# A two-layer graph network with two expert stages on one core: a one-hot matrix moves to ScalarE, one loop body grows from 3 steps to 12, and the opening is reordered

## The chip, the core and the metric

The kernel runs on one core of a Trainium2 chip. A core has five engines with instruction streams of their own: TensorE (PE, with a separate row PEld for its weight loads), VectorE (DVE), ScalarE (ACT), GpSimd (POOL) and SyncE (SP, which here only issues DMAs). They meet through semaphores that the program counts by hand. The metric is the device time of one execution in microseconds.

## The reference, cut to what matters

There are 3125 nodes with 256 features and 50000 edges, sorted by destination. Four residual stages follow each other, each on the layer-normed `x`:

```python
x = x + L0_gnn(norm(x), ...)   # hyperbolic graph layer, edges weighted, summed by one end
x = x + L0_ffn(norm(x), ...)   # shared MLP plus 4 experts, top 2
x = x + L1_gnn(norm(x), ...)   # 4-head graph attention, softmax over the edges of a node
x = x + L1_ffn(norm(x), ...)   # 32 experts, each row goes to its best one
```

Both graph layers gather a row of a table for one end of each edge, compute a coefficient from it and from the row of the other end, and add the weighted rows up by node. In the kernel the adding up is a matrix product: a one-hot matrix (edge by node of its block) times the gathered rows. Building that one-hot matrix for the second graph layer is one of the operations that the change moves.

## The kernel before, in words

Nodes are cut into 25 blocks of 125 (`BN`, `NB`). The edges, grouped by block, are cut into items of 512, and there is room for 124 items; those behind the last real one read padding. All engines run the same list of steps.

**The opening.** POOL builds constant tables with masks and `affine_select`, among them `of_block` (121 x 2 x 25 x 125, bfloat16), and signals `tables_built` when all are there. DVE computes the block of every edge (`block_masks`, L1342 to L1351), copies the edges into `pay` (`payloads`), makes prefix sums and the list of items, norms the rows, and in `positions` (L1426) makes the place of every edge; `pos_ready` and `items_ready` follow. PE's `ranks` multiplies by `of_block`. ACT squares the rows and writes them to the table `table_gnn0` (L1109). SP waits for `pos_ready`, stores `pay` to `edges_by_dst` as a whole when the edges are already in order, waits for that store, waits for `items_ready` and then loads items. DVE splits the rows into three bfloat16 parts (L1711, L1715, L1717) that PE reads as `parts0`.

**The first edge phase** has 62 steps (`NH`) of two items. In each, POOL gathers 8 x 128 rows (`gather0`, L616) into one of three slots of `far0`; a slot is free again when `sum_mm` says that PE's sums (L793) of three steps before are done. ACT makes the one-hot matrix `hot_e0` with 8 Abs and one Relu (`own_nodes0`, L1116 and L1119). DVE is a chain of some 60 small operations with 8 dot products among them (L1520) and ends in `hot_w` (L1599), which PE's sums read. `edge_steps` writes step 0, a loop of 19 turns with 3 steps in its body, and 4 more steps behind the loop, for PE, ACT and DVE alike. SP and POOL have loops of their own.

**Between the phases** DVE, ACT and PE work on the dense parts while POOL scatters the edges by source (`scatter(1)`, 400 calls); the second phase begins when both are done.

**The second edge phase** has 31 steps (`NH1`) of four items, in `edge_steps1` with 6 steps in a body. In step n, DVE takes the maxima by node (`own_tops`), adds sums of step n-1, and in `weigh` makes the one-hot matrix `hot_e` in one operation (L1644), passes on `far_parts` of step n+1 (L1638, `ad_ready`), and reduces PE's `own_scores` (L803, signal `edge_mm`) to attention logits; ACT takes their exponential and scales the gathered rows (`messages`, L1166), with four `pens` (L1150) among them. PE then turns `ad` (L815), does the rest of the sums of step n-1 (L757), and the scores of step n+1 (L837, L841), which DVE's `tops` (L1665) read.

Of the kernel before, what the change touches and what calls it, by code (L numbers as in the profile page):

```python
# [93 lines left out]
TURNS0 = (NH - 4) // 3  # L94
# [17 lines left out]
def edge_steps(engine, body, *counts):  # L112

    body(0, 0, lambda k: k // 3, NH - 1)
    with engine.Fori(0, TURNS0) as it:
        for c, per in counts:
            c.enter(it, per)
        for u in range(1, 4):  # L120
            body(it * 3 + u, u % 3, lambda k, u=u: it + (u + k) // 3, 4)
    for c, per in counts:
        c.leave(TURNS0, per)
    for n in range(1 + 3 * TURNS0, NH):
        body(n, n % 3, lambda k, n=n: (n + k) // 3, NH - 1 - n)
# [23 lines left out]
def gnn_moe_kernel(nc, x, src, dst, edge_weight, g0_w, g0_b, sW1, sb1, sW2, sb2, sW3, sb3, eW1, eb1, eW2, eb2,  # L149
# [9 lines left out]
    with ctx:  # L159
# [54 lines left out]
        def cut_tmp(n, dt=F32):  # L214
            v = tmp_all[0:KEYS, prep_at[0]:prep_at[0] + n]
            prep_at[0] += n
            assert prep_at[0] <= NB * D - D
            return v if dt is F32 else v.bitcast(dt)

        of_block = cut_tmp(NB * EP, BF16).rearrange("p (w h n) -> p w h n", w=2, h=NB)  # L220
        spread = tmp_all[0:EP, prep_at[0]:prep_at[0] + 106].bitcast(BF16)
# [52 lines left out]
        hot_e = [cut(T1 * BN).rearrange("p (j n) -> p j n", n=BN) for _ in range(2)]  # L274
        pen = [cut(T1 * 64, BN, BF16) for i in range(2)]
# [35 lines left out]
        def cut_acc(n, parts=128):  # L311
# [47 lines left out]
                 "dve_step hot_ready tables_built totals_mm base_ready base_mm ge_ready items_mm ranks_ready part0_ready squared rank_mm rank_free pos_ready items_ready staged_0 staged_1 "  # L359
# [5 lines left out]
                 "sel_ready ad_ready local1_ready turn1_mm turn1_read hot1_ready own_ready sum1_mm sum1_read "  # L365
# [22 lines left out]
        def _(sp):  # L388
# [97 lines left out]
            sp.wait_ge(S["pos_ready"], 1)  # L486
# [6 lines left out]
            with sp.Else():  # L493
                scatter_staging(0)
# [38 lines left out]
        def _(pool):  # L533
# [37 lines left out]
            pool.memset(own_key, 0.0)  # L571
            step(pool.memset(of_block, 0.0))
# [8 lines left out]
            for k in range(2):  # L581
                for off in range(2):
                    step(pool.affine_select(out=of_block[:, k, :, :], in_=of_block[:, k, :, :], compare_op=ALU.not_equal,
                                            fill=1.0, base=-64 * k - 32 * off, pattern=[[-1, NB], [0, EP]],
                                            channel_multiplier=1))
# [104 lines left out]
        def _(pe):  # L690
# [36 lines left out]
            def ranks():  # L727

                pe.wait_ge(S["ranks_ready"], 1)
                for v in range(2 * NB):  # L730
                    which, h = v % 2, v // 2
                    if v >= 4:
                        pe.wait_ge(S["rank_free"], v - 3)
                    pe.matmul(bank[v % 4][0:EP, 0:EC], before[:, :], hot_all[:, which, h, :], start=True, stop=False)
                    pe.matmul(bank[v % 4][0:EP, 0:EC], of_block[:, which, h, :], seen_parts, start=False, stop=True)\
                        .then_inc(S["rank_mm"], 1)
# [313 lines left out]
            turn0(0, 0)  # L1050
            pe.wait_ge(S["parts_ready"], 1)
            near_rows(0, 0, FIRST_ROWS, first=True)
            turn0(1, 1)
# [29 lines left out]
        def _(act):  # L1083
# [11 lines left out]

            act.wait_ge(S["w_turned"], 1)
# [64 lines left out]

            def messages(slot, tiles):
                for j in tiles:
                    for h in range(H):
                        part = far1[slot % 3][:, j, h * C1:(h + 1) * C1]
                        last = act.activation(part, part, ACT.Copy, scale=ad[slot % 2][:, j, h:h + 1])  # L1166
                return last

            def edges1(n, slot, lap, left):
# [21 lines left out]
                if left >= 2:  # L1191
                    pens(later, 3, u + 5, 1 - par)

# [32 lines left out]
            near_norms(0, 0, range(5))  # L1226
            serve(lambda: act.activation(ball2[:, 3:4], ball2[:, 1:2], ACT.Tanh))
            act.wait_ge(S["hot_e_ready"], 1)
            own_nodes0(1, 1)
            hot_copies0(1, 1)  # L1230
            near_norms(0, 0, range(5, T))
            near_norms(1, 1, range(5))
            edge_steps(act, edges0, (asked, 3))
# [23 lines left out]
            for n in range(2):  # L1257
                local_copy(n, 1 + 5 * n, (1 + 5 * n) % 2)
                for q in range(IPH1):
                    pens(n, q, 2 + 5 * n + q, (2 + 5 * n + q) % 2)  # L1260
            edge_steps1(act, edges1, (asked, 12))
# [14 lines left out]
        def _(dve):  # L1276
# [54 lines left out]
            dve.wait_ge(S["consts"], 1)  # L1331
            dve.wait_ge(S["edges_loaded"], 80)
# [30 lines left out]
            def payloads():  # L1363
# [6 lines left out]
                dve.tensor_copy(pay[1][:, :, 1], key[1])  # L1370
# [270 lines left out]
            def weigh(n, slot, lap, left, meanwhile):  # L1641

                far, w = far1[slot % 3], ad[slot % 2]
                tt(hot_e[slot % 2], iota_row[:, :].unsqueeze(1).to_broadcast([128, T1, BN]),  # L1644
                   local1[slot % 3].unsqueeze(2).to_broadcast([128, T1, BN]), ALU.is_equal).then_inc(S["hot1_ready"], 1)
# [72 lines left out]
            dve.wait_ge(S["parts_ready"], 1)  # L1718
            do(dve.memset(rest, 0.0))
            ball_of_bias()  # L1720
            for j in range(T):
                dot(0, 0, 16 * T, j)
            edge_steps(dve, edges0, (own, 3 * STEPS0), (asked, 3))
# [419 lines left out]
```

## Time and profile before

| | |
|---|---|
| median of 3 runs | 2859.6 us (2859.14 to 2859.92) |
| profiled execution, its own time | 2853.33 us |
| its span, first to last instruction | 2851.4 us |
| busy: PE, PEld, DVE | 60%, 44%, 68% of the span |
| busy: ACT, POOL | 31%, 59% of the span |
| mean granted TensorE clock | 0.776 of full speed |
| edge phase 1, edge phase 2 | about 149 to 1027 us, about 1711 to 2582 us |

The span is one execution under the profiler; 1.9 us lie around it. Busy shares are means over stages with different limits, so the argument goes by stage. In a row of the timeline stand start, duration (of the merged run of equal instructions), engine, line, operation, tiles and shapes, count, and in brackets how long the engine had been idle and what ended that.

### The profile page before, as it was taken

The numbers are of one execution on the slowest core, as the hardware profiler recorded it, in microseconds if no ns is written. First come the engines' busy times: TensorE is split into PE (matmuls) and PEld (weight loads), VectorE is DVE, ScalarE is ACT, GpSimd is POOL, SyncE is SP. The second block draws the span as 40 slices with busy tenths as digits, with TensorE's granted clock in tenths as the row PEclk, the third lists the DMA queues.
The fourth block names the chain that finished last, engine by engine and source line by source line (L and its number), as shares of the span: only waits on it lengthen the run. The fifth ranks groups of instructions, "written<-read, shape, count | busy, mean of one in ns | idle before, by whom it ended". The sixth has DMA issues, their size and how long they took to land.

```text
span 2851.4 us, 44345 instructions
## 1 busy us (share of the span) xinstructions
PE 1723.6 (60%) x9388; PEld 1249.1 (44%) x9389; DVE 1953.0 (68%) x7847; ACT 887.3 (31%) x2948; POOL 1687.3 (59%) x1591
## 2 busy tenths in 40 slices
PE   2366666666666613208895527777777777774191
PEld 1145445444554412105563415555555555554161
DVE  8878887887786776793224528878787878787251
ACT  1143443343443311111121005353534444432020
POOL 3355555555555488887777866566656565630425
PEclk8678888888887856657877758888888988895596
DMA  3223333333236640001000133232323234742153
GB/s 90 78 75 79 81 78 78 80 82 80 76 74 69 68 107 2 2 2 3 3 2 3 20 101 84 74 79 79 82 76 79 78 80 78 83 43 60 48 183 112
DMA packets 164196, 188.94 MB, mean 66 GB/s; under 512 B 89143, under 2 KB 130593, under 8 KB 163962
## 3 DMA queue, kind: packets, MB, share of 16 engines
q0 software_dynamic: 66816, 141.22, 24.5%
q1 hardware_dynamic: 83702, 31.43, 4.5%
q10 hardware_dynamic: 13444, 13.93, 1.6%
q14 instruction: 178, 1.45, 0.2%
q8 instruction: 56, 0.92, 0.1%
HBM read 156.49 MB, written 28.88 MB: 65 GB/s over the span
## 4 chain that ended last, share of the span: by engine, by line
DVE 36%; PE 27%; issue 23%; POOL 5%; DVEq 4%; DMA 4%; ACT 1%; SPq 0%; POOLq 0%; ACTq 0%
PE bank L757 6%; DVE work L1665 5%; PE bank L793 4%; PE bank L938 3%; POOL work L616 3%; PE bank L901 2%; DVE work L1644 2%; DVE acc_all L1675 2%; DVE bank L1520 2%; DMA work<-table_gnn,work 2%; DMA work<-edges_by_dst 1%; DVE work L1520 1%; PE bank L1028 1%; PE bank L971 1%; PE bank L828 1%
## 5 line engine op out<-in xcount | busy, mean ns | idle before, releaser
L616 POOL DMA_INDIRECT work<-table_gnn,work x496 | 491.3, 991 | 475.7 <-PE bank L793 247.8
L601 POOL DMA_INDIRECT edges_by_src<-stage_pay,stage_pos x400 | 535.4, 1338 | 122.0 <-issue 115.5
L1665 DVE TENSOR_REDUCE work<-bank 125x4 f32<-125x512 f32 x496 | 305.2, 680 | 122.6 <-PE bank L841 119.5
L793 PE MATMUL bank<-work 128*125 128x257 f32 x992 | 312.8, 484 | 107.0 <-DVE work L1599 107.0
L1094 ACT ACTIVATE work<-bank 128x1 f32<-128x1 f32 (+5 forms) x675 | 161.0, 280 | 619.7 <-PE bank L821 199.5
L793 PEld LDWEIGHTS bank<-work 128*125 128x125 f32 x992 | 237.4, 245 | 180.4 <-DVE work L1599 129.9
L776 PE MATMUL bank<-acc_all,work 125*128 x992 | 217.5, 317 | 152.2 <-DVE work L1520 134.6
L640 POOL DMA_INDIRECT rows<-table_gnn,work x176 | 190.5, 1082 | 137.0 <-PE bank L757 71.6
L640 POOL DMA_INDIRECT work<-table_gnn,work x160 | 180.3, 1127 | 95.3 <-PE bank L757 51.6
L640 POOL DMA_INDIRECT tmp_all<-table_gnn,work x160 | 177.3, 1108 | 96.2 <-issue 51.0
L1520 DVE CUSTOM_DVE_ANT_0 bank<-work,bank 128x256 f32<-128x256 f32 x496 | 210.8, 426 | 30.4 <-DMA work<-table_gnn,work 18.9
L837 PE MATMUL bank<-work,ident_n 125*125 125x512 bf16 x496 | 205.8, 415 | 36.8 <-DVE work L1665 36.8
L841 PEld LDWEIGHTS bank<-work,w_l 96*125 96x125 bf16 x1984 | 193.4, 140 | 43.3 <-issue 2.2
L1116 ACT ACTIVATE work<-iota_row,work 128x125 f32<-128x125 f32 x496 | 150.3, 385 | 193.1 <-DVE work L1494 193.1
L841 PE MATMUL bank<-work,w_l 96*125 96x128 bf16 x1984 | 198.8, 223 | 0.0
L776 PEld LDWEIGHTS bank<-acc_all,work 125*128 125x128 bf16 x992 | 101.7, 109 | 209.3 <-issue 176.9
L885 PE MATMUL bank<-ident,work 125*128 125x125 f32 x150 | 22.7, 307 | 246.1 <-issue 121.7
L776 PE MATMUL bank<-tmp_all,work 125*128 x496 | 157.8, 318 | 0.0
L885 PEld LDWEIGHTS bank<-ident,work 125*128 125x128 f32 x150 | 19.0, 158 | 250.9 <-issue 122.1
L938 PE MATMUL bank<-work,w_l 128*128 128x375 f32 (+1 forms) x360 | 113.4, 474 | 16.0 <-ACT work L1203 16.0
L757 PE MATMUL bank<-rows,work 128*125 128x260 f32 x352 | 110.5, 468 | 10.5 <-issue 10.4
L665 POOL DMA_INDIRECT x_by_expert<-rows,place x25 | 29.7, 1188 | 145.1 <-issue 145.1
(487 smaller groups left out, 3974.6 us busy)
## 6 DMA issues: line engine op xcount, KB each, us to landing
work<-table_gnn,work POOLq DMA_INDIRECT x656
x_by_expert<-work ACTq DMA_DIRECT2D x1, 7168.0 KB, 27.3
tmp_all<-x_by_expert SPq DMA_DIRECT2D x14, 512.0 KB, 4.8
y_by_expert<-work SPq DMA_DIRECT2D x14, 512.0 KB, 3.2
edges_by_src<-stage_pay,stage_pos POOLq DMA_INDIRECT x400, 2.6
table_gnn<-rows ACTq DMA_DIRECT2D x1, 3295.9 KB
table_gnn<-rows ACTq DMA_DIRECT2D x1, 3137.2 KB
x_rows<-in_x_dram SPq DMA_DIRECT2D x1, 3125.0 KB
```

Of the source, the lines that this page charges most:

```text
L601: pool.indirect_dma_start(out=buckets[which], out_offset=bass.IndirectOffsetOnAxis(ap=stage_pos[par][:, c:c + 1], axis=0), in_=stage_pay[p ...
L616: pool.indirect_dma_start(out=far0[slot][:, j, 0:S0], out_offset=None, in_=table0, in_offset=bass.IndirectOffsetOnAxis(ap=ebuf0[slot].bitc ...
L640: pool.indirect_dma_start(out=far1[slot][:, j, :], out_offset=None, in_=table1, in_offset=bass.IndirectOffsetOnAxis(ap=ebuf[slot].bitcast( ...
L757: mm = pe.matmul(bank[6 + k % 2][0:BN, 0:SA], hot_e[slot % 2][:, j, :], far1[slot % 3][:, j, 0:SA], start=(jj == 0), stop=(jj == SUB - 1))
L776: mm = pe.matmul(bank[1 + j % 5][:, 0:S0], hot_n0[slot][:, j * 128:(j + 1) * 128], parts0[q][:, bass.ds(blocks[j // SUB] * SP, S0)], start ...
L793: mm = pe.matmul(bank[6 + k][0:BN, 0:S0], hot_w[:, j, :], far0[slot][:, j, 0:S0], start=(jj == 0), stop=(jj == SUB - 1))
L837: pe.matmul(to.rearrange("p (h e) -> p h e", h=H), ident_n[:, :], pen[slot % 2][:, j * 128:(j + 1) * 128].unsqueeze(1).to_broadcast([BN, H ...
L841: mm = pe.matmul(to[:, h * 128:(h + 1) * 128], sel_head[:, j % (T1 // 2) * H + h, 0:BN], ad_T[slot % 2][:, j // (T1 // 2) * 128:(j // (T1 ...
L938: mm = pe.matmul(to[:, 0:n], w, v, start=(q == 0), stop=(q == len(pairs) - 1))
L1094: return act.activation(to, of, ACT.Copy)
L1520: dve.tensor_tensor_reduce(out=near, in0=far0[slot][:, j, 0:D], in1=near, scale=1.0, scalar=0.0, op0=ALU.mult, op1=ALU.add, accum_out=gram ...
L1665: dve.tensor_reduce(tile_max[slot % 2][:, j, :], bank[(slot * T1 + j) % 3][0:BN, :].rearrange("p (h e) -> p h e", h=H), AX.X, ALU.max).the ...
```

## The change

1. In the second edge phase the one-hot matrix `hot_e` is made by ACT (`own_nodes1`: 16 Abs and one Relu a step, one step ahead, at the end of ACT's step) and no longer by DVE in `weigh`.
2. The body of the first phase's loop has 12 steps (`LAP0 = 4`): 4 turns instead of 19, and 13 steps behind the loop instead of 4. SP's and POOL's loops stay.
3. SP stores `pay` when the new `pay_ready` tells that it is filled, not when `positions` has ended.
4. `of_block` is a broadcast copy by ACT from a small `block_row` that DVE adds up; POOL's memset and four `affine_select` for it are gone.
5. Before the first phase: PE turns the one-hot matrices of steps 0 and 1 before `parts_ready`; ACT makes that of step 1 before `near_norms` of step 0; DVE does the dots of step 0 first, with `ball_of_bias` in between, and clears `rest` after them.

```diff
-TURNS0 = (NH - 4) // 3
+LAP0 = 4
+TURNS0 = (NH - 4) // (3 * LAP0)
...
-        for u in range(1, 4):
-            body(it * 3 + u, u % 3, lambda k, u=u: it + (u + k) // 3, 4)
+        for u in range(1, 3 * LAP0 + 1):
+            body(it * (3 * LAP0) + u, u % 3, lambda k, u=u: it * LAP0 + (u + k) // 3, 4)
...
-    for n in range(1 + 3 * TURNS0, NH):
+    for n in range(1 + 3 * LAP0 * TURNS0, NH):
...
+        block_row = cut_tmp(2 * NB).rearrange("p (w h) -> p w h", w=2)
...
+        distance1 = rows_all[:, T1 * S1:T1 * S1 + T1 * BN].rearrange("p (j n) -> p j n", n=BN)
...
-            sp.wait_ge(S["pos_ready"], 1)
+            sp.wait_ge(S["pay_ready"], 1)
             sp.wait_ge(S["order_known"], 1)
...
-            step(pool.memset(of_block, 0.0))
...
-            for k in range(2):
-                for off in range(2):
-                    step(pool.affine_select(out=of_block[:, k, :, :], in_=of_block[:, k, :, :], compare_op=ALU.not_equal,
-                                            fill=1.0, base=-64 * k - 32 * off, pattern=[[-1, NB], [0, EP]],
-                                            channel_multiplier=1))
...
+                pe.wait_ge(S["of_block_ready"], 1)
...
             turn0(0, 0)
+            turn0(1, 1)
             pe.wait_ge(S["parts_ready"], 1)
             near_rows(0, 0, FIRST_ROWS, first=True)
-            turn0(1, 1)
...
+            act.wait_ge(S["block_row_ready"], 1)
+            copy(of_block, block_row.unsqueeze(3).to_broadcast([KEYS, 2, NB, EP])).then_inc(S["of_block_ready"], 1)
...
+            def own_nodes1(n, slot, first=False):
+
+                act.wait_ge(S["local1_ready"], n + 1)
+                if first:
+                    act.wait_ge(S["table1_written"], 16)
+                else:
+                    act.wait_ge(S["hot1_ready"], n)
+                for j in range(T1):
+                    last = act.activation(distance1[:, j, :], iota_row[:, :], ACT.Abs, scale=-1.0,
+                                          bias=local1[slot % 3][:, j:j + 1])
+                last.then_inc(S["dist_ready"], 1)
+                act.wait_ge(S["dist_ready"], n + 1)
+                if not first:
+                    act.wait_ge(S["sum1_mm"], (n - 1) * IPH1)
+                act.activation(hot_e[slot % 2], distance1, ACT.Relu, scale=-1.0, bias=1.0).then_inc(S["hot1_ready"], 1)
...
                 if left >= 2:
                     pens(later, 3, u + 5, 1 - par)
+                if left >= 1:
+                    own_nodes1(n + 1, slot + 1)
...
             hot_copies0(0, 0)
-            near_norms(0, 0, range(5))
-            serve(lambda: act.activation(ball2[:, 3:4], ball2[:, 1:2], ACT.Tanh))
             act.wait_ge(S["hot_e_ready"], 1)
             own_nodes0(1, 1)
             hot_copies0(1, 1)
+            near_norms(0, 0, range(5))
+            serve(lambda: act.activation(ball2[:, 3:4], ball2[:, 1:2], ACT.Tanh))
...
+            own_nodes1(0, 0, first=True)
             edge_steps1(act, edges1, (asked, 12))
...
+            rows_of_keys = ident[0:KEYS, :].rearrange("p (w a n) -> p w a n", w=2, a=2)
+            tt(block_row, rows_of_keys[:, :, 0, 0:NB], rows_of_keys[:, :, 1, 0:NB], ALU.add).then_inc(S["block_row_ready"], 1)
...
-                dve.tensor_copy(pay[1][:, :, 1], key[1])
+                dve.tensor_copy(pay[1][:, :, 1], key[1]).then_inc(S["pay_ready"], 1)
...
-                tt(hot_e[slot % 2], iota_row[:, :].unsqueeze(1).to_broadcast([128, T1, BN]),
-                   local1[slot % 3].unsqueeze(2).to_broadcast([128, T1, BN]), ALU.is_equal).then_inc(S["hot1_ready"], 1)
...
-            do(dve.memset(rest, 0.0))
-            ball_of_bias()
-            for j in range(T):
-                dot(0, 0, 16 * T, j)
+            for j in range(T):
+                if j == 5:
+                    ball_of_bias()
+                dot(0, 0, 16 * T, j)
+            do(dve.memset(rest, 0.0))
```

## Rows read from the trace of the kernel before

**Rows 1.** Chain that ended last, 0 to 175 us: start, us, what.

```profile
14.47 3.34 DVE work L1346
...
21.56 3.71 DVE work L1348
...
99.90 11.19 DMA edges_by_dst<-pay
```

**Rows 2.** Timeline of all engines, 0 to 150 us.

```profile
8.24 2.35 DVE L1333 TENSOR_SCALAR ident_n<-ident 125x125 bf16<-125x125 f32 x1 [7.04 <-DMA work<-in_edge_weight_dram]
...
13.89 0.58 DVE L1345 TENSOR_SCALAR work<-work 125x800 f32<-125x800 f32 x1
14.10 14.05 POOL L583 TENSOR_SCALAR_AFFINE_SELECT tmp_all<-tmp_all 121x3125 bf16<-121x3125 bf16 x4
```

**Rows 3.** Timeline of all engines, 95 to 133 us.

```profile
115.53 0.17 DVE L1494 TENSOR_TENSOR work<-item_base,work 128x8 f32<-128x8 f32 x1 [9.12 <-DMA work<-edges_by_dst]
...
117.90 6.84 DVE L1715 TENSOR_TENSOR rows<-rows,acc_all 125x6425 f32<-125x6425 f32 x1
...
119.04 6.52 POOL L616 DMA_INDIRECT work<-table_gnn,work  x1 [0.31 <-issue]
```

**Rows 4.** DMA, 72 to 112 us: GB/s in 40 slices of 1 us.

```profile
GB/s 8 115 108 105 101 105 104 120 107 90 104 103 104 103 103 104 104 103 104 103 104 103 104 103 104 103 104 104 105 103 103 115 140 118 138 128 144 109 19 0
```

**Rows 5.** Timeline of all engines, 130 to 190 us.

```profile
133.04 5.41 DVE L1719 MEMSET rows<- 125x6425 f32 x1 [1.41 <-issue]
...
148.91 0.17 DVE L1545 TENSOR_SCALAR work<-work 128x8 f32<-128x8 f32 x1
```

**Rows 6.** First DVE line of a step, L1494, 163 to 851 us: ns min/median/max, first and last start.

```profile
L1494 DVE TENSOR_TENSOR work<-item_base,work x51: 157/166/204, 163.8 to 850.1; 128x8 f32<-128x8 f32 x51
...
  issue: 34.2, 16
```

**Rows 7.** Timeline of DVE, 270 to 301 us: steps 9 to 11 of phase 1.

```profile
272.52 0.17 DVE L1494 TENSOR_TENSOR work<-item_base,work 128x8 f32<-128x8 f32 x1
...
277.28 0.43 DVE L1520 CUSTOM_DVE_ANT_0 bank<-work,bank 128x256 f32<-128x256 f32 x1 [0.96 <-DMA work<-table_gnn,work]
...
287.98 0.17 DVE L1494 TENSOR_TENSOR work<-item_base,work 128x8 f32<-128x8 f32 x1 [1.91 <-issue]
...
300.71 0.17 DVE L1494 TENSOR_TENSOR work<-item_base,work 128x8 f32<-128x8 f32 x1
```

**Rows 8.** Chain that ended last, 255 to 305 us: the sums of step 7.

```profile
259.29 5.40 PE bank L793 x16
```

**Rows 9.** Waits, 165 to 851 us: us in total, times, longest.

```profile
DVE bank L1520 <- DMA work<-table_gnn,work: 11.9, 12, 2.7
```

**Rows 10.** Timeline of DVE, 850 to 930 us: two steps in the padding.

```profile
871.45 0.17 DVE L1494 TENSOR_TENSOR work<-item_base,work 128x8 f32<-128x8 f32 x1 [4.82 <-issue]
887.55 0.17 DVE L1494 TENSOR_TENSOR work<-item_base,work 128x8 f32<-128x8 f32 x1 [3.37 <-DMA work<-edges_by_dst]
```

**Rows 11.** DVE's one-hot of phase 2, L1644: ns min/median/max, first and last start.

```profile
L1644 DVE TENSOR_TENSOR work<-iota_row,work x31: 2229/2234/2242, 1711.7 to 2565.6; 128x2000 f32<-128x2000 f32 x31
```

**Rows 12.** Timeline of DVE, 1941 to 1972 us: one step of phase 2.

```profile
1966.84 2.24 DVE L1644 TENSOR_TENSOR work<-iota_row,work 128x2000 f32<-128x2000 f32 x1
```

**Rows 13.** Timeline of PE, same stretch.

```profile
1966.16 0.61 PE L803 MATMUL bank<-work,tmp_all 125*128 125x24 bf16 x16 [3.19 <-DVE work L1631]
1969.33 0.44 PE L815 MATMUL bank<-ident_b,work 128*96 128x128 bf16 x2 [2.57 <-DVE work L1638]
```

**Rows 14.** Timeline of ACT, same stretch.

```profile
1954.36 0.67 ACT L1150 ACTIVATE work<-bank,far_off 125x512 bf16<-125x512 f32 x1
...
1970.50 0.26 ACT L1176 ACTIVATE work<-work 128x64 f32<-128x64 f32 x1 [6.13 <-DVE work L1653]
```

**Rows 15.** Timeline, 95 to 133 us: ACT's one-hot of phase 1.

```profile
115.74 2.42 ACT L1116 ACTIVATE work<-iota_row,work 128x125 f32<-128x125 f32 x8 [37.51 <-DVE work L1494]
...
118.19 1.04 ACT L1119 ACTIVATE work<-work 128x1000 bf16<-128x1000 f32 x1
```

More of the change, by code:

```diff
@@ L358, in gnn_moe_kernel @@
         names = ("cleared edges_loaded x_loaded w0_loaded w1_loaded w2_loaded w3_loaded w4_loaded pads_written consts "
-                 "dve_step hot_ready tables_built totals_mm base_ready base_mm ge_ready items_mm ranks_ready part0_ready squared rank_mm rank_free pos_ready items_ready staged_0 staged_1 "
+                 "dve_step hot_ready tables_built block_row_ready of_block_ready pay_ready totals_mm base_ready base_mm ge_ready items_mm ranks_ready part0_ready squared rank_mm rank_free pos_ready items_ready staged_0 staged_1 "
                  "staged1_0 staged1_1 scattered_0 scattered_1 scattered1_0 scattered1_1 "
@@ L364, in gnn_moe_kernel @@
                  "local_ready abs_ready msg_act hot_e_ready turned hot_n_ready dot_mm nd_read dot_read "
-                 "sel_ready ad_ready local1_ready turn1_mm turn1_read hot1_ready own_ready sum1_mm sum1_read "
+                 "sel_ready ad_ready local1_ready turn1_mm turn1_read hot1_ready dist_ready own_ready sum1_mm sum1_read "
                  "coef_ready sum_mm sum_read max_mm "
@@ L493, in _ @@
             with sp.Else():
+                sp.wait_ge(S["pos_ready"], 1)
                 scatter_staging(0)
@@ L570, in _ @@
             pool.memset(earlier, 0.0)
-            pool.memset(own_key, 0.0)
-            step(pool.memset(of_block, 0.0))
+            step(pool.memset(own_key, 0.0))
             for off in range(2):
@@ L1230, in _ @@
             hot_copies0(1, 1)
+            near_norms(0, 0, range(5))
+            serve(lambda: act.activation(ball2[:, 3:4], ball2[:, 1:2], ACT.Tanh))
             near_norms(0, 0, range(5, T))
             near_norms(1, 1, range(5))
-            edge_steps(act, edges0, (asked, 3))
+            edge_steps(act, edges0, (asked, 3 * LAP0))
             act.wait_ge(S["zeros_ready"], 1)
@@ L1718, in _ @@
             dve.wait_ge(S["parts_ready"], 1)
+            for j in range(T):
+                if j == 5:
+                    ball_of_bias()
+                dot(0, 0, 16 * T, j)
             do(dve.memset(rest, 0.0))
-            ball_of_bias()
-            for j in range(T):
-                dot(0, 0, 16 * T, j)
-            edge_steps(dve, edges0, (own, 3 * STEPS0), (asked, 3))
+            edge_steps(dve, edges0, (own, 3 * LAP0 * STEPS0), (asked, 3 * LAP0))
             for k, b in enumerate(item_regs(0, NH - 1)):
```

## The prediction

> **What bounds the kernel now.** The page and its busy shares came first: no engine is busy all along, DVE most with 68%, so the answer lies in who waits for whom, stage by stage. Next came the chain of what ended last, cut into stretches, then the timeline of each stretch, engine by engine, then single lines with the times of their first and last instruction. Three stretches matter; in the dense parts and the tail between them nothing is changed, and they are taken to shift as they are. (POOL's scatter in front of phase 2 follows POOL's last gather of phase 1, so it too begins earlier by what phase 1 and the opening gain.)
>
> In the opening the chain runs on DVE. While POOL makes `of_block` with four affine selects of 14.05 us, DVE's operations L1346 to L1348 take from 14.47 to 25.27 us, although L1345, of the same size, had taken 0.58 [rows 1, 2]. Later the chain leaves DVE for SP's store of `pay`, 11.19 us, which starts only at 99.90, when the positions are done [rows 1]; DVE sits idle until the first items have landed at 115.53 and starts L1715 at 117.90 [rows 3]. Step 0 begins at 148.91 [rows 5].
>
> In phase 1, DVE's first operations of 51 steps lie between 163.8 and 850.1, so a step takes 13.73 on average [rows 6]. The mean hides two kinds: 287.98 to 300.71 is 12.73, but 272.52 to 287.98 is 15.46, and there DVE sat idle for 1.91 with nothing to wait for, at the place where the loop turns back [rows 7]. That happens 16 times in the stretch [rows 6].
>
> In phase 2, DVE's L1644 takes 2.234 us in each of 31 steps [rows 11], and L1638, which passes on the next step's parts, comes behind it: in the step at 1966.84 it ends at about 1969.1 [rows 12]. PE has finished its scores at 1966.77 and idles 2.57 us for L1638, until 1969.33 [rows 13]. Both chains of the step, DVE's own and PE's, go through L1644.
>
> **The change part by part.** *One-hot on ACT, what DVE gains.* Without L1644, L1638 would run at about 1966.85 and PE's L815 at about 1967.1, against 1969.33 [rows 12, 13]. DVE's reduction behind it needs PE's scores, done at 1966.77, so it is no later than L1638's end at 1967.05. Each step loses 2.23: 31 x 2.234 = 69 us. If PE's signal reaches DVE 0.2 late, it is 63; more than 69 is not in this row.
>
> *What ACT pays.* The nearest rows are ACT's one-hot of phase 1: 8 Abs in 2.42, and 1.04 for a Relu of 1000 elements in a row [rows 15]. 16 Abs make 4.84; a Relu of 2000 lies between 1.04 and 2.08, and I take 1.9, as most of it goes by elements: 6.7 us a step. They begin where ACT ends its step now, 1955.03, and end at 1961.7. ACT's next duty for DVE is the exponential at 1970.50, ahead of which it idles 6.13 [rows 14]; in the shorter step that is due at 1968.3. From 1955.0 to 1968.3 there is room for 13.3, less about 0.5 for two small operations, so 12.8 against 6.7. Behind the new block wait just these two and the exponential. I cost it at nothing; the cover is ACT's idle time, and if it were gone, each us beyond 12.8 would cost 31 us. The wait for PE's sums in the block is for sums that end with the matmuls right behind L815, some 10 us earlier in the step.
>
> The page "ScalarE: Activation LUTs" of the Trainium skill speaks against this move: its section "Rules for kernel authors" gives such cheap operations to VectorE and not to ScalarE. An estimate from its costs in "What ACT_TABLE_LOAD costs" is 6.5 us for the 17 instructions. The trace agrees on the price (6.7 from rows 15 against 2.23 on DVE), and what is left open is who has the time to spare; that is the first rival below.
>
> *12 steps a turn.* A turn costs 15.46 - 12.73 = 2.73 [rows 7]. In the 50 intervals from 163.8 to 850.1 there are 16 now and 4 afterwards. By that alone it is 12 x 2.73 = 33 us. But POOL's gathers are close behind: step 7's sums end at 264.69 [rows 8], they free the slot for step 10's rows, and those are there at 277.28, 12.59 later, where DVE waits 0.96 for them [rows 7]. Between these points no turn lies. So once the turns are gone, every step is like this one: wait 0.96, as long as steps take 12.75. How much of a wait is paid? 686.3 = 50 x 12.73 + 16 x 2.73 + 6.1, while the waits for gathers in that stretch add up to 11.9 [rows 9], so about half. Let a step take P and wait x: P = 12.73 + 0.5 x and x = 0.96 - 2 (P - 12.75) (a step longer by 1 gives the gather 2 more), hence P = 12.98. Then 50 x 12.98 + 4 x 2.73 = 660, which is 26 less than 686. Bounds: the wait wholly absorbed, P = 12.73, 39 less; wholly paid, P = 13.06, 22 less. I take 26, by the mean just worked out.
>
> The last ten steps read padding and wait for item loads: 3.37 in a straight step, 4.82 where the loop turns [rows 10]. Two turns fall away there: 3 us, between 0 and 5.
>
> The longer body costs the other engines nothing in the sum: PE and ACT turn at the same step as DVE, and their stalls are beside DVE's. The trace has no body of 12 steps; a stall on PE or ACT that is longer than DVE's, by up to 2.7 more, would cost 4 x 2.7 = 11 at most, which is inside the bounds.
>
> *The opening.* Without the affine selects, L1346 to L1348 fall from 10.8 to about 2.6 (0.58 for one input, up to 1.0 for two), and L1333 with its neighbours from 2.35 to about 0.6 [rows 1, 2]: all of DVE's chain is 10 us earlier, and positions end at 89 instead of 99. ACT's copy for `of_block`, 6250 elements, is about 6.4 by the Relu's rate [rows 15]; it lies in ACT's idle start, long before PE's ranks. If that cover were gone, it would cost 6.
>
> The store of `pay` moves to some 40 us earlier, under DVE's work. From its end to the first items it was 115.53 - 111.09 = 4.4 [rows 1, 3]. So items land at 94, under DVE's L1711, and L1715 can start at 97 and not at 117.90: 21 us. The table's write must be over by then: it keeps the DMA queues at some 104 GB/s from 73 to 104 now [rows 4], so 63 to 94 afterwards. SP has its weight loads ahead of the store; nothing queued behind the store is wanted before the items.
>
> Then comes what is late next, the gathers of step 0. With DVE's L1715 a gather takes 6.52 [rows 3], and now L1711, L1715 and L1717 stand in a row over them, until 111. About three of eight get through; five more and the landing take some 8.5 of the usual 12.59 [rows 7, 8]. In the old order memset and bias filled that time; now the dots stand first and wait. Afterwards the same operations follow, 148.91 - 133.04 = 15.9 [rows 5], less some 2.3 which DVE waited among them for ACT's one-hot of step 1, now made earlier: step 0 at 111 + 8.5 + 13.6 = 133. Gain 16; 10 if fewer gathers get through, 21 if the wait costs nothing.
>
> **The sum.** 69 + 26 + 3 + 16 = 114. The profiled execution takes 2853.3 (span 2851.4), so 2739; the median of the runs shown is 6.3 above it, and the same difference makes it 2745 us.
>
> **The rivals.** *ScalarE sets the pace of phase 2* (the rule above). For it: 6.7 us of work are added to each step, and ACT takes its work in order, so PE's `turn_local` and the exponentials stand behind the block. Against: 6 us to spare in the worked step. If the block meets a wait and delays the exponential by 1 to 2 us a step, 31 to 62 of the 69 are lost: 2776 to 2807.
>
> *The longer body gains little*: the instructions of a new step come no faster straight on than over a turn, so the 2.73 per three steps stay in some form. For it: the stall has no releaser in the trace, so what is waited for isn't seen. Against: the steps inside a body run without it. The gain in phase 1 is then 0 to 15: 2759 to 2774.
>
> *More than forecast*: the wait for gathers is absorbed, and the opening gains 21: 2745 - 13 - 5 = 2727, and down to about 2705 if, besides, PE, which would idle 2.2 less in front of L815, were granted more than the mean of 0.776 of its clock there (a guess of some 0.7 us a step; no row prices it).
>
> *Slower than before*: ACT's block takes longer than 12.8 + 114/31 = 16.5 us a step, 2.5 times its rows; from there each step loses more than all else gains, and at 18 us the time is about 2906. Nothing in rows 14 and 15 points there.
>
> **How the numbers follow.** Forecast 0.60; ScalarE at the pace 0.13; little from the body 0.12; more 0.11; slower or no effect 0.04. The predicted time is that of the likeliest, 2745, whose own range is 2725 to 2762 (bounds 22 to 39, 10 to 21, 63 to 69). From 2705 to 2790 the range takes in nearly all of "more" and "little" and half of ScalarE's case. A measurement of this kernel tells 0.2%, some 5.7 us, from no change. Faster by more than that: 0.95; within it: 0.01; slower: 0.04.
>
> **What the profile of the changed kernel would show.** Step 0 near 133 us; in phase 1 steps of 13.0 with a stall of DVE after each twelfth, and waits of about 0.5 for gathers in nearly all others; phase 2 steps shorter by 2.2, no DVE line between the add and L1638's successor, PE's idle time ahead of its `ad` turn down from 2.57 to about 0.3, ACT's block of 6.7 us ending before the next exponential is asked for. The prediction is wrong if DVE idles for ACT's exponential in phase 2, if steps of phase 1 stay above 13.4, or if step 0 begins after 140.

## The result, and the profile after

The changed kernel takes 2740.41 us (median, 2738.82 to 2744.59), the kernel before 2859.37 in the same comparison: a ratio of 0.9591, 95% interval 0.9574 to 0.9609. The forecast was 2745. The profiled execution has a span of 2738.9 us, 112.5 less than before, at a mean granted TensorE clock of 0.783 (0.776 before).

The stretches are measured between first starts of the same operation in both traces: DVE's `local_nodes0` (L1494 before, L1516 after), its `far_parts` (L1638, now L1660), and PE's last sums of phase 1. An interval is the time from one such start to the next, a turn is the jump back at the end of a loop body, and the ring is the three slots of `far0` that the gathers of phase 1 fill.

| stretch (us) | before | after | gain | forecast |
|---|---|---|---|---|
| step 0 begins | 148.9 | 134.5 | 14.4 | 16 |
| from there to the first of the 50 intervals | 14.9 | 11.3 | 3.6 | in the 16 |
| 50 intervals of phase 1 | 686.3 | 665.8 | 20.5 | 26 |
| the rest of phase 1 (padding) | 175.1 | 167.9 | 7.2 | 3 |
| to the first `far_parts` of phase 2 | 660.5 | 662.3 | -1.8 | 0 |
| 30 intervals of phase 2 | 855.5 | 791.0 | 64.5 | 69 with the last step |
| the rest | 310.2 | 306.1 | 4.1 | 0 |

*The opening.* First the timeline of all engines after, 0 to 148 us, the lines that answer to [rows 1, 2, 3, 5].

```profile
4.92 5.41 ACT L1093 ACTIVATE tmp_all<-tmp_all 121x6250 bf16<-121x6250 f32 x1 [2.83 <-DVE tmp_all L1353]
...
12.30 0.57 DVE L1368 TENSOR_SCALAR work<-work 125x800 f32<-125x800 f32 x1
12.91 0.99 DVE L1369 TENSOR_TENSOR work<-work 125x800 f32<-125x800 f32 x1
13.93 0.99 DVE L1370 TENSOR_TENSOR work<-work 125x800 bf16<-125x800 f32 x1
...
51.87 0.35 SPq L493 DMA_DIRECT2D edges_by_dst<-pay  x1
...
95.99 6.85 DVE L1735 TENSOR_TENSOR rows<-rows,acc_all 125x6425 f32<-125x6425 f32 x1
96.39 7.45 POOL L614 DMA_INDIRECT work<-table_gnn,work  x1 [89.28 <-DMA work<-edges_by_dst]
104.15 6.40 POOL L614 DMA_INDIRECT work<-table_gnn,work  x1 [0.31 <-issue]
110.85 0.95 POOL L614 DMA_INDIRECT work<-table_gnn,work  x1 [0.30 <-issue]
...
120.07 0.43 DVE L1542 CUSTOM_DVE_ANT_0 bank<-work,bank 128x256 f32<-128x256 f32 x1 [10.35 <-DMA work<-table_gnn,work]
...
128.92 5.41 DVE L1743 MEMSET rows<- 125x6425 f32 x1 [1.27 <-issue]
...
134.46 0.22 DVE L1567 TENSOR_SCALAR work<-work 128x8 f32<-128x8 f32 x1
```

DVE's operations that ran beside the selects, L1368 and L1370 (then L1346 and L1348), now take 0.57 and 0.99 (3.34 and 3.71 in [rows 1]). The copy for `of_block` took 5.41 in ACT's idle start, where 6.4 was costed. The store is issued at 51.87, and L1735 (then L1715) starts at 95.99 in place of 117.90. Two gathers get through beside DVE's long two-input operations, in 7.45 and 6.40; then each takes 0.95. DVE waits 10.35 for them ahead of the dots and clears `rest` only afterwards.

*Phase 1.* The first line of a step, as [rows 6], and below it the waits of DVE in the same stretch, as [rows 9] (us in total, times, longest).

```profile
L1516 DVE TENSOR_TENSOR work<-item_base,work x51: 159/166/173, 145.8 to 811.5; 128x8 f32<-128x8 f32 x51
...
  issue: 6.6, 3
```

```profile
DVE bank L1542 <- DMA work<-table_gnn,work: 23.1, 28, 2.7
```

The idle time at the loop's turn falls from 34.2 in 16 places to 6.6 in 3, and the waits for gathers double, from 11.9 to 23.1.

*Phase 2.* One step in the timeline: PE, DVE and ACT, which answer to [rows 12 to 14].

```profile
1927.45 0.60 PE L802 MATMUL bank<-work,tmp_all 125*128 125x24 bf16 x16 [3.20 <-DVE work L1653]
1928.47 0.44 PE L814 MATMUL bank<-ident_b,work 128*96 128x128 bf16 x2 [0.42 <-DVE work L1660]
```

```profile
1927.36 0.86 DVE L1695 SCALAR_TENSOR_TENSOR acc_all<-acc_all,work,bank 125x65 f32 x4
1928.13 0.20 DVE L1660 TENSOR_SCALAR work<-work 128x192 bf16<-128x192 bf16 x1
1928.25 0.55 DVE L1669 TENSOR_REDUCE work<-bank 128x128 f32<-128x384 f32 x1
```

```profile
1941.94 4.73 ACT L1171 ACTIVATE rows<-iota_row,work 128x125 f32<-128x125 f32 x16
1946.78 1.87 ACT L1177 ACTIVATE work<-rows 128x2000 f32<-128x2000 f32 x1
...
1951.66 0.22 ACT L1192 ACTIVATE work<-work 125x16 f32<-125x16 f32 x1 [2.70 <-DVE work L1644]
1955.62 0.26 ACT L1193 ACTIVATE work<-work 128x64 f32<-128x64 f32 x1 [3.74 <-DVE work L1673]
```

DVE's add is followed straight by L1660; PE idles 0.42 ahead of its `ad` turn, where it idled 2.57 [rows 13]. ACT's block takes 4.73 + 1.87, and ACT still idles 2.70 and 3.74 before the two exponentials, 6.4 of a step.

### The profile page after: what moved, and what is told of

It reads as the page before. It is cut to its first block, busy times and chain, and to the rows that moved or that the text cites. A ratio compares the mean times of both kernels' runs of the same rounds, so it can differ in the third digit from the quotient of the medians.

```text
span 2738.9 us, 44245 instructions
## 1 busy us (share of the span) xinstructions
PE 1710.1 (62%) x9388; PEld 1241.5 (45%) x9389; DVE 1866.9 (68%) x7817; ACT 1093.6 (40%) x3476; POOL 1615.5 (59%) x1586
## 4 chain that ended last, share of the span: by engine, by line
DVE 29%; PE 28%; issue 22%; POOL 8%; DMA 7%; DVEq 4%; ACT 1%; SPq 0%; POOLq 0%; ACTq 0%
POOL work L614 6%; PE bank L756 6%; PE bank L792 5%; DVE work L1685 5%; PE bank L937 4%; DMA work<-table_gnn,work 3%; PE bank L900 2%; DVE acc_all L1695 2%; DVE bank L1542 2%; PE bank L970 1%; DMA work<-edges_by_dst 1%; PE bank L1027 1%; DMA x_rows<-in_x_dram 1%; PE bank L1019 1%; PE bank L827 1%
## 5 line engine op out<-in xcount | busy, mean ns | idle before, releaser
L614 POOL DMA_INDIRECT work<-table_gnn,work x496 | 493.8, 996 | 448.4 <-PE bank L792 212.6
L792 PE MATMUL bank<-work 128*125 128x257 f32 x992 | 301.3, 470 | 99.6 <-DVE work L1621 99.6
L792 PEld LDWEIGHTS bank<-work 128*125 128x125 f32 x992 | 229.7, 238 | 169.0 <-DVE work L1621 122.4
L638 POOL DMA_INDIRECT rows<-table_gnn,work x176 | 176.4, 1002 | 135.1 <-PE bank L756 67.7
L638 POOL DMA_INDIRECT tmp_all<-table_gnn,work x160 | 160.5, 1003 | 95.1 <-issue 50.4
L638 POOL DMA_INDIRECT work<-table_gnn,work x160 | 159.4, 996 | 90.9 <-issue 42.7
L1171 ACT ACTIVATE rows<-iota_row,work 128x125 f32<-128x125 f32 x496 | 146.8, 393 | 0.0
L1140 ACT ACTIVATE work<-work 128x8 f32<-128x8 f32 x62 | 12.9, 209 | 254.4 <-DVE work L1610 254.4
```

The lines of the kernel that those rows point to most:

```text
L614: pool.indirect_dma_start(out=far0[slot][:, j, 0:S0], out_offset=None, in_=table0, in_offset=bass.IndirectOffsetOnAxis(ap=ebuf0[slot].bitc ...
L638: pool.indirect_dma_start(out=far1[slot][:, j, :], out_offset=None, in_=table1, in_offset=bass.IndirectOffsetOnAxis(ap=ebuf[slot].bitcast( ...
L792: mm = pe.matmul(bank[6 + k][0:BN, 0:S0], hot_w[:, j, :], far0[slot][:, j, 0:S0], start=(jj == 0), stop=(jj == SUB - 1))
```

## The experiments

The stretches are those of the table above, in us; each ratio is to the kernel before in the same comparison.

| kernel | median | ratio to before (95%) | step 0 | 50 intervals | padding | phase 2 |
|---|---|---|---|---|---|---|
| before | 2859.4 | | 148.9 | 686.3 | 175.1 | 855.5 |
| after | 2740.4 | 0.9591 (0.9574 to 0.9609) | 134.5 | 665.8 | 167.9 | 791.0 |
| u1 one-hot on DVE | 2800.9 | 0.9801 (0.976 to 0.9842) | 133.7 | 663.1 | 163.5 | 854.4 |
| u2 body of 3 | 2772.9 | 0.97 (0.966 to 0.974) | 134.6 | 686.2 | 172.3 | 797.2 |
| u3 late store | 2746.9 | 0.9605 (0.9566 to 0.9644) | 144.2 | 667.3 | 165.7 | 792.8 |
| u4 selects on POOL | 2745.8 | 0.9612 (0.9577 to 0.9647) | 144.4 | 666.9 | 160.6 | 789.5 |
| t1 Abs twice | 2741.1 | 0.9584 (0.9558 to 0.961) | 134.7 | 663.8 | 167.2 | 795.5 |
| t2 Abs three times | 2838.1 | 0.9924 (0.99 to 0.9947) | 133.6 | 664.9 | 168.6 | 882.2 |
| t3 split wait | 2726.3 | 0.9525 (0.95 to 0.955) | 134.5 | 650.9 | 168.2 | 793.3 |
| t4 clearing first | 2730.2 | 0.9545 (0.9521 to 0.9569) | 124.4 | 662.5 | 165.9 | 790.2 |
| v1 t3 and t4 | 2718.6 | 0.9507 (0.9485 to 0.9529) | 125.0 | 649.9 | 163.5 | 792.9 |
| v2 v1, long bodies | 2689.2 | 0.9406 (0.9384 to 0.9428) | 124.8 | 639.4 | 163.7 | 776.4 |
| v3 t3, body of 3 | 2767.9 | 0.9679 (0.9647 to 0.9711) | 134.4 | 682.2 | 169.1 | 798.1 |
| v4 one-hot on ACT alone | 2796.7 | 0.9777 (0.9748 to 0.9805) | 148.9 | 685.6 | 175.2 | 794.4 |

The theory is the prediction's: each part gains in a stretch of its own, phase 2 by DVE's operation, phase 1 by turns less what the ring of gathers takes back, the opening by DVE's chain. Four kernels each undo one part of the change.

**u1: the one-hot matrix back on DVE.**

```diff
-                if left >= 1:
-                    own_nodes1(n + 1, slot + 1)
...
-            own_nodes1(0, 0, first=True)
...
                 far, w = far1[slot % 3], ad[slot % 2]
+                tt(hot_e[slot % 2], iota_row[:, :].unsqueeze(1).to_broadcast([128, T1, BN]),
+                   local1[slot % 3].unsqueeze(2).to_broadcast([128, T1, BN]), ALU.is_equal).then_inc(S["hot1_ready"], 1)
```

> The changed kernel with the one-hot matrix of phase 2 back on DVE and ScalarE's block gone; all else as changed. Theory (each step of phase 2 carries DVE's 2.2 us on its path, ScalarE's block costs nothing): 31 x 2.16 to 2.23 = 67 to 69 us come back, 2807 to 2809 us against 2740. Rival (ScalarE's block gives part of it back through waits of its own): then the step without it is shorter than thought and less comes back, 2770 to 2795. Rival (phase 2 is shorter for another reason, such as TensorE's clock): under 20 us come back.

Phase 2 takes 854.4, as before the change (855.5), 63.4 more than after: 2.11 an interval. The median rose by 60, between the theory's 67 and the first rival's 55; the stretches ahead of phase 2 were 7.4 shorter in this execution, without an edit there, so the stretch decides and not the total. PE's waits, first of the changed kernel in its phase 2, then of u1:

```profile
PE bank L814 <- DVE work L1660: 17.4, 29, 2.7
```

```profile
PE bank L814 <- DVE work L1657: 77.5, 29, 2.8
```

The 60.1 us between the two are, but for 3.3, what the stretch gained: the operation stood on PE's path, and ACT's block takes nothing back that can be seen here. So ScalarE doesn't set the pace. TensorE's clock has a small part at most: in phase 2 the granted clock is 0.88 in the changed kernel and 0.85 in u1, but PE is busy for 629.1 and 636.2 us there, so no more than some 7 of the 63.4 can go by it.

**u2: 3 steps in the body** (`LAP0 = 1`).

> The changed kernel with 3 steps in the body of phase 1 again. Theory (a turn costs some 2.3 to 2.7 us of DVE's time, and about half of what is saved goes into waits for gathers): phase 1 grows by 21 to 28 us with its padding steps, 2761 to 2768. Rival (turns are paid in full, 14 x 2.4 to 2.7): 2774 to 2778. Rival (the body gains little, the gain of phase 1 has another source): 2740 to 2750.

The 50 intervals take 686.2, 20.4 more and the same as before the change, and the padding 4.4 more: 24.8 for phase 1, where the theory had 21 to 28. The total of 2772.9 lies above the theory's 2768, next to the rival's 2774, since phase 2, which the edit doesn't touch, takes 6 more. (With ScalarE's block as it is in the change, phase 2 took 794.4 to 798.1 in the three kernels with 3 steps in the body of phase 1 and 789.5 to 793.3 in the six with 12. Why is open.) Of DVE's waits in the 50 intervals:

```profile
DVE work L1516 <- issue: 32.9, 16, 2.5
DVE bank L1542 <- DMA work<-table_gnn,work: 16.4, 15, 2.6
```

**u3: the store waits for the positions**, and **u4: `of_block` by POOL again.**

```diff
-            sp.wait_ge(S["pay_ready"], 1)
+            sp.wait_ge(S["pos_ready"], 1)
```

> The changed kernel with the store of pay waiting for the positions again. Theory (store, items, DVE's second split and the gathers stand in a row): the store starts at 88.5 in place of some 60, takes 7 to 11 beside the table's write, items at 100 to 104 in place of 95.7, step 0 later by 5 to 9: 2745 to 2750. Rival (the gathers of step 0 are held up by DVE's big operations anyway): under 2743.

The store starts at 89.56 and takes 10.86 (11.19 in [rows 1]); L1735 starts at 107.13 in place of 95.99 and step 0 at 144.2, 9.8 later, where 5 to 9 were expected. The total rises by 6.5, inside the forecast, though the intervals of the two ratios overlap.

```diff
-            step(pool.memset(own_key, 0.0))
+            pool.memset(own_key, 0.0)
+            step(pool.memset(of_block, 0.0))
...
+            for k in range(2):
+                for off in range(2):
+                    step(pool.affine_select(out=of_block[:, k, :, :], in_=of_block[:, k, :, :], compare_op=ALU.not_equal,
+                                            fill=1.0, base=-64 * k - 32 * off, pattern=[[-1, NB], [0, EP]],
+                                            channel_multiplier=1))
...
-            act.wait_ge(S["block_row_ready"], 1)
-            copy(of_block, block_row.unsqueeze(3).to_broadcast([KEYS, 2, NB, EP])).then_inc(S["of_block_ready"], 1)
```

> The changed kernel with of_block made by POOL's memset and four affine selects again. Theory (the selects slow DVE's operations beside them by about 10 us in all, and DVE is the opening's chain): positions at 98 to 99, step 0 and all behind it 9 to 11 later, 2749 to 2752. Rival (something else in the opening ends at the same time): 2740 to 2745.

DVE's and POOL's lines of u4 in the timeline are again those of [rows 1, 2]:

```profile
14.12 14.05 POOL L587 TENSOR_SCALAR_AFFINE_SELECT tmp_all<-tmp_all 121x3125 bf16<-121x3125 bf16 x4
14.40 3.42 DVE L1371 TENSOR_SCALAR work<-work 125x800 f32<-125x800 f32 x1
```

Step 0 is 9.9 later, as the theory says, and phase 1 is still 11.0 late when its 50 intervals end; but the padding then took 160.6 in place of 167.9, and the total rises by 5.4 only, less than the theory's 9 and next to the rival's 2745. The padding varies among the kernels with 12 steps in the body, from 160.6 to 168.6, without an edit there. Why is open; so the totals of u3 and u4 say less than their step 0.

**t1 and t2: ScalarE's Abs issued twice and three times.** The later passes write the same values again.

```diff
-                for j in range(T1):
-                    last = act.activation(distance1[:, j, :], iota_row[:, :], ACT.Abs, scale=-1.0,
-                                          bias=local1[slot % 3][:, j:j + 1])
-                last.then_inc(S["dist_ready"], 1)
-                act.wait_ge(S["dist_ready"], n + 1)
+                for again in range(2):
+                    for j in range(T1):
+                        last = act.activation(distance1[:, j, :], iota_row[:, :], ACT.Abs, scale=-1.0,
+                                              bias=local1[slot % 3][:, j:j + 1])
+                    last.then_inc(S["dist_ready"], 1)
+                    act.wait_ge(S["dist_ready"], n * 2 + again + 1)
```

> The changed kernel with the 16 Abs of ScalarE's block issued twice into the same place (the second pass waits for the first): the block takes 11.4 us in place of 6.6. Theory (room of 12.8 us a step, ScalarE idles 6.4 of each step): 0 to 10 us longer, 2740 to 2750. Rival (ScalarE already sets the pace at places): 31 x 2 to 4.8, 2800 to 2890.

> The changed kernel with the 16 Abs issued three times: the block takes 16.2 us. Theory (room of 12.8): each step loses 3.2 to 3.4, some 100 us longer, 2835 to 2850. Rival (the room is wider since duties behind the block can wait too): under 2800. Rival (the room is narrower, other duties than the exponential are late first): over 2870.

Twice costs little: the median is 2741.1. Its phase 2 is 4.5 longer, at most 0.15 a step, and only 2.2 above the longest of the kernels with the same body and no edit there (789.5 to 793.3). Three times costs 91 in phase 2, 3.04 an interval. ACT's timeline of t2, and PE's wait in its phase 2:

```profile
1994.87 0.20 ACT L1193 ACTIVATE work<-work 125x16 f32<-125x16 f32 x1
1994.98 0.24 ACT L1194 ACTIVATE work<-work 128x64 f32<-128x64 f32 x1
...
2008.75 14.27 ACT L1172 ACTIVATE rows<-iota_row,work 128x125 f32<-128x125 f32 x48
2023.13 1.87 ACT L1178 ACTIVATE work<-rows 128x2000 f32<-128x2000 f32 x1
```

```profile
PE bank L827 <- ACT work L1093: 91.8, 31, 7.2
```

The exponentials now stand right behind the block, with no idle time ahead of them, and PE waits 91.8 in all for the small copy that ACT makes between the block and the exponentials, the first of ACT's duties to be late. The block took 16.25 (2008.75 to 2025.00) and cost 3.04 a step: by the difference the room is 13.2, where the prediction had 12.8.

**t3: gathers wait item by item.** The first four gathers of a step write into the part of a slot that the sums of its first item free.

```diff
                     if free is not None:
-                        pool.wait_ge(S["sum_mm"], free)
+                        pool.wait_ge(S["sum_mm"], free - 1)
                     take_wait()
                     for j in range(T):
+                        if j == SUB and free is not None:
+                            pool.wait_ge(S["sum_mm"], free)
+                            take_wait()
```

> The changed kernel with the wait ahead of a step's 8 gathers of phase 1 split: the first four wait for the sums of the first item of three steps before, the other four for those of the second. Theory (the ring of three slots makes the straight step 13.1 where DVE's own chain is 12.7): gathers begin up to 2.7 us earlier, waits of 23 us for gathers fall to a few, the step goes to 12.75 to 12.85, 12 to 18 us less, 2722 to 2728. Rival (the waits are covered by something else that is as late): within 4 of 2740.

The 50 intervals take 650.9, the total is 2726.3 as the theory had it, and the waits for gathers (23.1 in the changed kernel) all but go. So the ring made the straight step longer than DVE's own chain:

```profile
DVE bank L1545 <- ACT work L1096: 7.1, 20, 0.7
...
DVE bank L1545 <- DMA work<-table_gnn,work: 0.7, 1, 0.7
```

**v3: the same with 3 steps in the body** (`LAP0 = 1`).

> The split wait with 3 steps in the body of phase 1. Theory (a turn's stall and the wait for gathers cover each other in part, so what the longer body and the split wait give is not a plain sum): the 50 intervals of phase 1 take 686 less half of the 16 us of waits, 678 to 681, in all 2764 to 2768; the longer body is then worth 28 to 30 there in place of 20. Rival (the two are independent): 671 there, 2758.

The 50 intervals take 682.2, near the theory's 678 to 681 and far from the rival's 671. The split wait is worth 4.0 with the short body and 14.9 with the long one; the long body is worth 31.3 with it and 20.4 without. The two are not independent: with the short body most of a gather's lateness costs nothing.

**t4: clearing ahead of the dots.**

```diff
-            for j in range(T):
-                if j == 5:
-                    ball_of_bias()
-                dot(0, 0, 16 * T, j)
             do(dve.memset(rest, 0.0))
+            ball_of_bias()
+            for j in range(T):
+                dot(0, 0, 16 * T, j)
```

> The changed kernel with DVE's clearing of rest and the norm of the bias ahead of the dots of step 0 again, in the 10.35 us in which DVE now waits for the gathers. Theory: the clearing (5.4) and the norm (4.5) fall into the wait, step 0 begins 7 to 9 earlier, 2731 to 2734. Rival (the clearing holds up POOL's gathers as the other big operations of DVE do, 6.4 us in place of 0.95 for one): 2 to 4 earlier, 2736 to 2739.

Step 0 is 10.0 earlier, a little more than the theory's 9. Timeline of t4, DVE and POOL:

```profile
103.86 6.40 POOL L614 DMA_INDIRECT work<-table_gnn,work  x1 [0.30 <-issue]
...
110.84 5.41 DVE L1739 MEMSET rows<- 125x6425 f32 x1 [1.41 <-issue]
111.81 0.95 POOL L614 DMA_INDIRECT work<-table_gnn,work  x1 [0.30 <-issue]
113.07 0.94 POOL L614 DMA_INDIRECT work<-table_gnn,work  x1 [0.31 <-issue]
...
120.88 0.43 DVE L1542 CUSTOM_DVE_ANT_0 bank<-work,bank 128x256 f32<-128x256 f32 x1
...
129.82 0.43 DVE L1542 CUSTOM_DVE_ANT_0 bank<-work,bank 128x256 f32<-128x256 f32 x1 [1.91 <-DMA work<-table_gnn,work]
...
134.03 0.43 DVE L1542 CUSTOM_DVE_ANT_0 bank<-work,bank 128x256 f32<-128x256 f32 x1 [1.64 <-ACT work L1093]
```

The clearing doesn't hold up the gathers: 0.95 and 0.94 beside it, against 6.40 beside DVE's L1737. But a part of the gain is given back at once: the earlier step 0 waits 1.91 for the gathers of step 1 and 1.64 for ACT, and it takes 15.1 to the first of the 50 intervals in place of 11.3. That interval begins 6.2 earlier, and this is what the order is worth; the rest of the 10.2 in the total lies in stretches that the edit doesn't touch (3.3 in the 50 intervals, 2.0 in the padding).

**v1: t3 and t4 together.**

> The changed kernel with both of the edits that helped: the split wait ahead of the gathers and the clearing ahead of the dots. Theory (one acts in the opening, the other in each step of phase 1): the gains add, 14 and 10 of 2740, 2713 to 2719. Rival (the earlier start of step 0 is given back while phase 1 finds its rhythm of gathers): 2722 to 2728.

2718.6: 21.8 less than after, of the 24.3 that the two give by themselves.

**v2: v1 with long bodies in both phases.** Each loop makes one pass, of 57 and of 24 steps.

```diff
-LAP0 = 4
+LAP0 = 19
...
-TURNS1 = (NH1 - 4) // 6
+LAP1 = 4
+TURNS1 = (NH1 - 4) // (6 * LAP1)
...
-        for u in range(1, 7):
-            body(it * 6 + u, u % 6, lambda k, u=u: it * 2 + (u + k) // 3, 4)
+        for u in range(1, 6 * LAP1 + 1):
+            body(it * (6 * LAP1) + u, u % 6, lambda k, u=u: it * (2 * LAP1) + (u + k) // 3, 4)
...
```

> As the kernel before it in this list, with 57 steps in the body of phase 1 (one pass) and 24 in that of phase 2 (one pass). Theory (each pass over the end of a body costs DVE some 2.2 to 2.8, and with the gathers no longer in the way it is gained in full): three stalls fewer in each phase, 6 to 7 and 7 to 8 us, 13 to 15 less than that kernel. Rival (straight code is loaded no faster, the longer body brings stalls of its own): within 4 of it, or above.

29.4 less than v1, twice the forecast, and the fastest kernel here: 2689.2. Phase 1 gains 10.5 and phase 2 16.5. In phase 2 of v1 both DVE and PE have a stall at each of three turns (waits, DVE and then PE):

```profile
DVE work L1527 <- issue: 9.0, 3, 3.6
```

```profile
PE bank L759 <- issue: 11.1, 3, 4.4
```

In v2 neither row is there. The theory had counted DVE's alone. The two stalls overlap, as the timeline of v1 at the first turn shows (PE and DVE):

```profile
1817.76 2.52 PE L759 MATMUL bank<-rows,work 128*125 128x260 f32 x5 [3.28 <-issue]
```

```profile
1818.78 0.18 DVE L1527 TENSOR_TENSOR work<-work,item_base 128x16 f32<-128x16 f32 x1 [2.63 <-issue]
```

PE idles from 1814.48 and DVE until 1818.78, 4.3 in all; the three turns come to 14.0. By the starts of `far_parts`, the three intervals that hold a turn in v1 are 11.9 shorter in v2, the three behind them 2.1 longer, and the other 24 together 6.7 shorter, so a part of the 16.5 lies away from the turns. PE is also busy for less: the windows of phase 2, first v1, then v2 (span, busy time of PE, PEld, DVE, ACT, POOL with instructions, granted clock, DMA share, GB/s).

```profile
1616.00:2409.50 793.50, 632.18 (x4380) 471.34 (x4380) 610.91 (x1918) 574.75 (x1914) 480.14 (x479) 0.88 0.42 86
```

```profile
1602.00:2379.30 777.30, 623.18 (x4380) 467.02 (x4381) 605.11 (x1918) 574.50 (x1914) 483.63 (x479) 0.88 0.43 87
```

What takes the 9 us from PE's busy time, at the same granted clock, and how much of the 16.5 goes by it was not separated.

**v4: the one-hot matrix on ACT, alone.** The kernel before with `own_nodes1` and its calls, and L1644 gone; body, store, selects and order as before.

> The kernel before with the one-hot matrix of phase 2 on ScalarE alone; body, opening and store as before. Theory (the gain of phase 2 does not hang on the other parts): 63 to 67 less than before, 2793 to 2797. Rival (part of the gain needs the earlier start of phase 2): over 2800.

The median is 2796.7, inside the forecast; it is 60.1 less than the kernel before in the same comparison (2856.8), where 63 to 67 were expected. Phase 2 takes 794.4, 61.1 less: the gain needs no other part.

## Why the prediction was right

**Phase 2** was forecast at 2.234 a step and gave 2.15 (64.5 / 30). The mechanism is the forecast one: u1 and v4 show the same 61 to 63 with and without the other parts. The size is off since the row's duration was taken: [rows 12] shows L1644 from 1966.84 for 2.24, and what follows it starts 2.16 later, inside its last 0.08, in the same timeline:

```profile
1969.00 0.20 DVE L1638 TENSOR_SCALAR work<-tmp_all 128x192 bf16<-128x192 bf16 x1
```

The distance of two starts was the term to use. That PE would be granted more of its clock, a part of the case "more", did happen, from 0.85 to 0.88 in phase 2; the 0.776 named there is the mean of the whole execution.

**ACT's price** was 6.7 and is 6.6; the room was 12.8 and is 13.2 by t2. That block was costed at nothing, rightly, but not without a limit: t1's 11.4 cost at most 0.15 a step, t2's 16.25 cost 3.04. The rule of the Trainium skill that was weighed ("ScalarE: Activation LUTs", "Rules for kernel authors") is right on the price of one operation here, 6.6 on ACT against 2.16 on DVE. It would have been the wrong choice for the kernel: that rule doesn't ask which engine has time to spare.

**The turns.** Forecast: 12 turns fewer at 2.73, 33 in all, of which the ring takes back 6.8, leaving 26. Measured: 13 fewer (the body's last pass goes on without a stall, so 3 of 4 ends cost), and 20.5 gained. u2, t3 and v3 split this. With the split wait, which takes the ring out of the way, the longer body is worth 31.3, 2.4 a turn; the ring costs 14.9 with the long body and 4.0 with the short one, so it takes back 10.9. Its mechanism is the forecast one, and the mis-sized term is mainly its share: half of the wait was taken to be paid with either body, and 14.9 of 23.1 were with the long one, 4.0 of 16.4 with the short one. The turn was a little too dear as well: 2.73 is the difference of two intervals of [rows 7], one of which also held the wait of 0.96 for gathers, while the idle time that a turn brings on DVE is 34.2 / 16 = 2.14 [rows 6]. The 50 intervals of the kernels that share the changed phase 1 differ by as much as these misses (662.5 to 667.3), so the split is rough.

The Trainium skill ("Runtime: NRT & Kernel Launch", "Instruction fetch mechanics") says that a taken branch whose target lies outside what is fetched ahead has to wait for a fetch. The traces agree as far as they go: the stall stands at each jump back, 3 for 4 passes, and none is left with one pass (v2). The page gives no price; here it is 2.1 to 2.2 of DVE's idle time in phase 1 (34.2 / 16, 6.6 / 3). What is fetched, no row shows.

**The padding** was forecast at 3 and gave 7.2, two turns and something more. With 3 steps in the body it took 169.1 to 175.2, with 12 steps 160.6 to 168.6, so the sign holds, by little, and the size does not.

**The opening.** Forecast: step 0 at 133, measured 134.5; items and L1715's successor at 94 and 97, measured 95.5 and 95.99; two gathers beside DVE's operations where three were assumed; the dots at 119.5, measured 120.07. Step 0 begins 14.4 earlier, and the first of the 50 intervals 18.0. At this second point u3, u4 and t4 price three of the edits at 9.8, 9.9 and -6.2, in all 13.5 of the 18.0; the other 4.5 (the new order on PE and ACT, or what the edits do to each other) was not separated. That the dots now stand first and wait was in the prediction, its price was not: t4 puts it at 6.2 us, and DVE's new order is the one part of the change that was found to cost time.

In the sum the terms missed by -1.6 + 3.6 - 5.5 + 4.2 - 1.8, and -0.4 in phase 2 and what follows it (68.6 for 69), 1.5 less than the 114 in all: the miss in the turns and the gain in the padding about cancel, so the total is nearer than its terms, which is luck. The 2745 also holds 6.3 us by which the median before lay above its profiled execution. After the change the two agree (2740.41 and 2740.64), so the median came out 4.6 below the forecast, though the span fell by 1.5 less than worked out; the range was wide enough for either.

## What to carry to other kernels

Cost an operation on a busy chain by the distance from its start to the next one's, and ask of the engine that takes it over not how long it needs but how long it idles before its next duty; then add load to see where the room ends. A longer loop body pays in full only where nothing else waits at the turn: look for the ring that is as late as the stall, and free its slots in smaller pieces. Fill a wait that is sure to come (here 10.35 us for gathers) with the work that stands behind it.

## What the runs showed of the hardware that had not been expected

The clearing of 125 x 6425 elements (5.41 us) leaves POOL's gathers at 0.95 us each, while two-input operations of the same shape (6.85) stretch them to 6.40 and 7.45. The Trainium skill ("SBUF — State Buffer", "SBUF: two separate sides") says that a VectorE operation with two inputs from SBUF and a GpSimd operation that reads SBUF shut each other out of a shared pair of ports. The rows agree for the two-input operations: the gathers read their places from `work`, and they end at 103.84 and 110.55, within 1.0 us of the ends of L1735 (102.84) and L1737 (109.73). Beside the clearing, which reads nothing, they show no such hold.

In phase 2 the stall at a turn comes on PE (3.7 a turn) and on DVE (3.0 a turn), which falls idle 1.7 us later, so that a turn holds up one or the other for 4.3 to 5.3 us. Three turns fewer went with 16.5 us there, against 14.0 of such time, and in phase 1 with 10.5, against the 6.4 of idle time that DVE's rows of v1 show for them. Where the rest comes from stays open.
